# The gate stage in a new order: squares and deviation first on ScalarE, scan inputs one chunk later, variance and squares ahead

## The edit

ScalarE's list of a step is reordered: the squares stay first, the deviation (Ln and Exp of chunk k-1) follows the last tap directly, then come the copies of dt, B and C, now of chunk k-5 instead of k-4, then SiLU of u, then the take-over of the x pair, the gate's tanh, and SiLU of z. On TensorE the variance of chunk k-1 is placed ahead of the x pair of chunk k-2. On GpSimd the sum of squares of chunk k-1 is placed ahead of the gating of chunk k. The store of dt gets its own semaphores and goes one step later.

```diff
--- before.py
+++ after.py
@@ -1286,6 +1286,7 @@
         x4_stored = [sem(f"x4_stored{p}") for p in range(2)]
         z_stored = [sem(f"z_stored{p}") for p in range(2)]
         u_stored = [sem(f"u_stored{p}") for p in range(2)]
+        xd_stored = [sem(f"xd_stored{p}") for p in range(2)]
         bias_ready = sem("bias_ready")
         w_folded = sem("w_folded")
         x4_summed = sem("x4_summed")
@@ -1321,7 +1322,7 @@
         low_ready = sem("low_ready")
         parts_stored = [sem(f"parts_stored{i}") for i in range(PARTS_DEPTH)]
 
-        IN_DMAS, U_DMAS = 5, 3
+        IN_DMAS, U_DMAS = 5, 2
         VTAPS = 16
         loads = [(ln_gb, d["ln3_gb"]), (w_in, d["w_in"]), (cw, d["cw"]), (cb, d["cb"]), (w_x, d["w_x"]), (b_sa, d["b_sa"])]
         x2v, yv, x4v, zv, uv = (d[k].rearrange("b (h p) n -> b p h n", h=2) for k in ("x2", "y", "x4", "sz", "u"))
@@ -1379,8 +1380,12 @@
                 last = L - (k.s * NPX + (lo - 1) * WW)
                 sp.dma_start(d["u_reversed"][:, last - (hi - lo) * WW:last],
                              u_back[p][LANES - P:P, ROWS - hi:ROWS - lo, :].rearrange("c r w -> c (r w)")).then_inc(u_stored[p], DMA)
+
+            def store_xd(k):
+                lo, hi = 1 if k.is_first else 0, 1 if k.is_last else ROWS
+                px = bass.ds(k.s * NPX + (lo - 1) * WW, (hi - lo) * WW)
                 sp.wait_ge(xd_evac, k.c + 1)
-                sp.dma_start(d["dts"][:, b, :, px], xd[p][NBC:NBC + NDT, own]).then_inc(u_stored[p], DMA)
+                sp.dma_start(d["dts"][:, k.b, :, px], xd[k.p][NBC:NBC + NDT, lo * WW:hi * WW]).then_inc(xd_stored[k.p], DMA)
 
             def store_parts(k):
                 lo, hi = 1 if k.is_first else 0, 1 if k.is_last else ROWS
@@ -1399,6 +1404,8 @@
                     store_z(k.back(2))
                 if k.back(5).is_convolved:
                     store_u(k.back(5))
+                if k.back(6).is_convolved:
+                    store_xd(k.back(6))
                 if k.back(7).is_convolved:
                     store_parts(k.back(7))
 
@@ -1421,6 +1428,7 @@
                 sp.wait_ge(x4_stored[p], DMA * OWN // 2)
                 sp.wait_ge(z_stored[p], DMA * OWN // 2)
                 sp.wait_ge(u_stored[p], DMA * U_DMAS * B * (CHUNKS // 2 + 1 - p))
+                sp.wait_ge(xd_stored[p], DMA * B * (CHUNKS // 2 + 1 - p))
             for i in range(PARTS_DEPTH):
                 sp.wait_ge(parts_stored[i], DMA * ((B * (CHUNKS + 1) - 1 - i) // PARTS_DEPTH + 1))
 
@@ -1506,10 +1514,10 @@
                     clear(raw[0][:, :, 2:3, 1:WW + 1])
                 if k.back(4).is_convolved:
                     add_last_tap(k.back(4))
+                if k.back(1).is_real:
+                    sum_squares(k.back(1))
                 if k.is_real:
                     times_gate(k)
-                if k.back(1).is_real:
-                    sum_squares(k.back(1))
                 if k.is_real:
                     add_gated(k)
                 if k.back(5).is_convolved:
@@ -1667,7 +1675,7 @@
             def take_xd(k):
 
                 act.wait_ge(xd_ready, k.c + 1)
-                act.wait_ge(u_stored[k.p], k.c_pairs * U_DMAS * DMA)
+                act.wait_ge(xd_stored[k.p], k.c_pairs * DMA)
                 act.wait_ge(parts_stored[k.c % PARTS_DEPTH], k.c // PARTS_DEPTH * DMA)
                 if k.c >= 2:
                     act.wait_ge(rest_ready, k.c - 1)
@@ -1689,23 +1697,23 @@
                     rows_above(k.back(2))
                 if k.back(3).is_convolved:
                     last_tap(k.back(3))
-                if k.back(2).is_real:
-                    take_x(k.back(2))
                 if k.back(1).is_real:
                     deviation(k.back(1))
                 nc.scalar.preload_act_table_set("silu_and_others")
+                if k.back(5).is_convolved:
+                    take_xd(k.back(5))
+                if k.back(6).is_convolved:
+                    split_mid(k.back(6))
+                if k.back(4).is_convolved:
+                    silu_u(k.back(4))
+                if k.back(2).is_real:
+                    take_x(k.back(2))
                 if k.back(-1).is_real:
                     tanh_of(k.back(-1))
-                if k.back(4).is_convolved:
-                    silu_u(k.back(4))
                 if 0 <= k.back(2).s < OWN:
                     silu_z(k.back(2))
-                if k.back(4).is_convolved:
-                    take_xd(k.back(4))
-                if k.back(5).is_convolved:
-                    split_mid(k.back(5))
-
-            image_loop(act, step, LATE + 1, out=2)
+
+            image_loop(act, step, LATE + 2, out=2)
 
         @block.tensor
         def _(pe):
@@ -1762,10 +1770,10 @@
             def step(k):
                 if k.is_first:
                     sum_taps(k)
+                if k.back(1).is_real:
+                    variance(k.back(1))
                 if k.back(2).is_real:
                     project(k.back(2), (0, 1))
-                if k.back(1).is_real:
-                    variance(k.back(1))
                 if k.back(-1).is_real:
                     sum_taps(k.back(-1))
                 if 0 <= k.back(2).s < OWN:
```

## The computation

```python
gate = jax.nn.sigmoid(conv2d(y4, w_sa, b_sa, padding=1))
x4 = x3 + (y4 * gate)                       # layer 0 ends, x4 is layer 1's x
xn = _ln_cf(x4, ln_w, ln_b)                 # mean and variance over 192 channels
xz = jnp.einsum('dc,bchw->bdhw', in_proj_w, xn)
xc, z = jnp.split(xz, 2, axis=1)
xc = jax.lax.conv_general_dilated(xc, conv_w, (1, 1), 'SAME', feature_group_count=192)
u = jax.nn.silu(xc + conv_b[None, :, None, None])
x_dbl = jnp.einsum('kcd,bkdl->bkcl', x_proj_w, four_orders_of(u))
dts, Bv, Cv = jnp.split(x_dbl, [R, R + N], axis=2)
# later stages: dt, the scans, output norm, times silu(z), output projection, + x4
```

## The kernel as it stood

| what | value |
|---|---|
| time, median of 3 runs | 3297.71 us (3294.03 to 3302.38) |
| profiled execution, slowest core | 3296.32 us, span 3294.5 us |
| busy share of the whole span | VectorE 87%, TensorE matmul 77%, ScalarE 73%, GpSimd 63% |
| the stage: first and last normalized chunk start | 1224.5 and 1670.3 us |
| granted TensorE clock, 1276 to 1432 us (chunks with z) | 1.00 |
| granted TensorE clock, 1510 to 1614 us (chunks without z) | 0.67 to 0.82 |
| centerings of one chunk and the next, with z | 1334.68 and 1348.36 us |
| the same, without z | 1504.04 and 1519.47 us |
| VectorE idle before the normalization, with z / without z | 0.20 us / 1.96 us |
| SiLU of u, both halves (ScalarE) | 1.32 us |
| the three copies of dt, B, C (ScalarE) | 0.58, 0.57 and 0.61 us |
| ScalarE idle before those copies, with z / without z | 0.89 us / 3.79 us |
| 4 matmul records of the x projection of u, with z / without z | 1.94 us / 3.70 us |

### Profiler output for the unedited kernel

How to read it: one execution, slowest core, us unless ns; L and a number is a source line. 1 busy time by engine, 2 the same in 40 slices (tenths; PEclk the granted TensorE clock), 3 DMA queues, 4 the chain that set the end, 5 groups by cost and what they waited for, 6 DMA issues and landing times. The chain is left out here.

```text
span 3294.5 us, 33319 instructions; the slowest of 8 cores (3285.3 to 3294.5 us)
## 1 busy us (share of the span) xinstructions
PE 2538.5 (77%) x8064; PEld 1175.4 (36%) x8064; DVE 2862.4 (87%) x3323; ACT 2411.5 (73%) x3384; POOL 2077.4 (63%) x1461
## 2 busy tenths in 40 slices
PE   7999996399999968876747777776667767767768
PEld 3545444154445432222212222432123444444322
DVE  5999998789999819998878989998789999999968
ACT  5999996266666638987757888886578888888843
POOL 5899986145555447988755667995147555555743
PEclk9999997699999979997769999998789999999989
DMA  3222220334444324643327420003000000000147
GB/s 99 77 73 80 74 70 22 93 97 102 107 109 109 85 69 141 170 136 100 100 57 98 68 44 19 15 15 115 20 14 6 8 7 8 7 7 10 36 106 221
DMA packets 178910, 230.17 MB, mean 70 GB/s; under 512 B 41853, under 2 KB 91581, under 8 KB 176578
## 3 DMA queue, kind: packets, MB, share of 16 engines
q1 hardware_dynamic: 178722, 228.05, 27.1%
HBM read 124.74 MB, written 103.25 MB: 69 GB/s over the span
## 5 line engine op out<-in xcount | busy, mean ns | idle before, releaser
L2145 POOL TENSOR_TENSOR d_hc<-d_h,d_hc 128x512 f32<-128x512 f32 (+2 forms) x384 | 625.8, 1630 | 422.1 <-DVE d_h L2200 382.7
L2200 DVE TENSOR_TENSOR_SCAN d_h<-d_da,d_h,d_b_ps 128x512 f32<-128x512 f32 x680 | 841.2, 1267 | 18.5 <-issue 11.0
L2271 ACT ACTIVATE d_da<-d_dt,d_zero,d_a 128x512 f32<-128x512 f32 x704 | 517.6, 810 | 0.5
L2186 DVE TENSOR_TENSOR d_b_ps<-d_b_ps,d_du 128x1024 f32<-128x1024 f32 x352 | 426.0, 1210 | 71.5 <-PE d_b_ps L2365 55.5
L2405 PE MATMUL d_y_ps<-d_hc,d_ident 128*128 128x256 f32 (+1 forms) x1280 | 467.3, 489 | 11.2 <-POOL d_hc L2145 8.2
L299 POOL TENSOR_TENSOR a_qk<-a_qk,a_prod 128x512 f32<-128x512 f32 x264 | 336.3, 1274 | 51.1 <-ACT a_prod L530 31.9
L2365 PE MATMUL d_b_ps<-d_bcs,d_sel 128*64 128x512 bf16 (+1 forms) x960 | 236.1, 405 | 137.5 <-DVE d_h L2200 136.6
L2126 POOL TENSOR_TENSOR d_du<-d_dt,d_u 128x512 f32<-128x512 f32 x176 | 248.5, 1412 | 141.7 <-ACT d_dt L2262 78.1
L2351 PE MATMUL d_raw_ps<-d_dts,d_w_dt 128*64 128x512 f32 (+1 forms) x480 | 210.2, 678 | 165.1 <-ACT d_dt L2262 144.6
L2282 ACT COPY d_hc<-d_c_ps 128x512 f32<-128x512 f32 (+2 forms) x320 | 239.8, 749 | 99.9 <-PE d_c_ps L2365 99.2
L349 DVE SCALAR_TENSOR_TENSOR a_acc_ps<-a_raw,a_wdw,a_acc_ps 128x512 f32<-128x512 f32 x462 | 309.6, 747 | 0.0
(11 more groups left out here) (228 smaller groups left out, 5235.8 us busy)
## 6 DMA issues: line engine op xcount, KB each, us to landing
b_raw<-v SPq DMA_DIRECT2D x64, 288.0 KB, 6.0
a_x_in<-in_x SPq DMA_DIRECT2D x32, 384.0 KB, 3.8
x<-a_x SPq DMA_DIRECT2D x32, 384.0 KB, 3.0
v<-a_v_raw SPq DMA_DIRECT2D x32, 384.0 KB, 4.3
b_x<-x SPq DMA_DIRECT2D x32, 384.0 KB, 5.1
x<-b_x SPq DMA_DIRECT2D x32, 384.0 KB, 3.1
y<-b_y SPq DMA_DIRECT2D x32, 384.0 KB, 3.0
c_y<-y SPq DMA_DIRECT2D x32, 384.0 KB
```

The source lines that it names most:

```text
L2145: nc.gpsimd.tensor_tensor(c, states, c, ALU.mult).then_inc(hc_ready, 1)
L2186: nc.vector.tensor_tensor(b_ps[:, n], b_ps[:, n], du[x.p][:].unsqueeze(1).broadcast_to([LANES, 2, UNIT]), ALU.mult).then_inc(dbu_ready, 1)
L2200: nc.vector.tensor_tensor_scan(x.run(h[x.p][:, n]), x.run(da[x.p][:, n]), x.run(b_ps[:, n]), initial, ALU.mult, ALU.add).then_inc(scanned, 1)
L2271: nc.scalar.activation(da[x.p][:, n], dt[x.n % DT_DEPTH][:], ACT.Exp, scale=a[:, o:o + 1], bias=zero[:, 0:1]).then_inc(da_ready, 1)
```

## Timing with the edit

Slower: a run takes 0.66% more time than it did.

The changed kernel took 3320.05 us (median of 4) against 3297.4 us of the kernel before in the same comparison: ratio 1.0066, 95% interval 1.0038 to 1.0094. It is slower by about 22 us. Executions in which the cores of a die clearly ran at a lower clock than the rest are left out of the ratios, although a printed median and some wide intervals may still hold one.

What follows compares the result with a forecast made beforehand. VectorE was taken to bound the stage. Plus 41 us in steps with z, minus 26 us in steps without z and plus 1 us in the tail gave plus 16 us, so 3313 us, range 3301 to 3333 us.

Steps and rivals of the forecast that it cites:

- The bound: VectorE bounds the stage: own work about 13.47 us a step, idling 0.20 us of 13.68 in steps with z.
- a new ring in the 16 steps with a z pair: Next centering waits for the mean, behind the z pair, behind ScalarE's late take-over of the x pair: 16.6 us, not 13.68.
- The length of the ring: Steps with z: take-over starts at 10.9 us, first half ends at 11.6, mean ends 4.9 later: about 16.6 us.
- The loss in these steps: Steps with z: about 16.6 us in place of 13.68 us, counted for 14 of 16 steps: plus 41 us.
- this risk: TensorE's clock, granted in full before, falls in the new gaps and the z pair takes longer; no size given.
- The gain in the steps without z: VectorE no longer waits for ScalarE's Exp before normalizing (27.8 us over 15 steps): steps fall to 13.5 us, minus 26 us.
- The tail: End of the stage: one more step of delay adds 1 us or so.
- The sum: Whole kernel: 41 - 26 + 1 = plus 16 us, so 3313 us.
- The rival that the variance at the head of TensorE's list does the harm: Variance, waiting for the sum of squares, delays TensorE's later work; old order would give 3300 us or less; no chance given.

## Looking back

### Why the prediction was right, and which of its terms were mis-sized

In short: the change saved 27 us in the second half of the stage and lost 52 us in the first half. The main cause of the loss is one ScalarE statement, the take-over of the x pair, which now comes late in the list: TensorE's next two pieces of work stand behind it, and VectorE's next step behind those. With this statement alone put early for the first 16 chunks, 38 of the 52 us went away.

A step runs from one centering on VectorE to the next. The x pair and the z pair are the two halves of the input projection on TensorE, 8 matmul records each; they use the same PSUM tiles, so the z pair must wait until ScalarE has taken the x pair over. Only the first 16 chunks have a z pair.

- **The bound: right.** The forecast started from VectorE, with about 13.47 us of own work in a step, idle only where another engine is late. Where nothing is late, a step of the changed kernel is 13.38 to 13.39 us.
- **The main cause: a new ring in the 16 steps with a z pair, right.** The take-over of the x pair moved behind the deviation, the copies of dt, B and C, and SiLU of u on ScalarE; the z pair needs it, and the mean stands behind the z pair on TensorE. The next centering waits for the mean. With only the take-over put early for these 16 chunks, they took 231.4 us in place of 269.4 us, against 217.4 us before, and the kernel took about 3279 us, against about 3296 us for the kernel before on that chip. The 14 us that were left lie in the first four steps and two later ones, and no run separates their cause. With only the mean put ahead of the z pair it took 3299.15 us, since SiLU of z and the squares close a second, shorter ring (14.79 us).
- Each engine takes its list in order, and that makes the ring: the mean's input lay ready for 7.1 us. By the Trainium skill, page "PSUM — Partial Sum Buffer", section "Engine vs sequencer instructions", the queues of ScalarE, VectorE and GpSimd are strictly first in, first out, and matmuls start and finish in program order; the trace agrees, as the mean started at 1360.33 us, behind the z pair that had started at 1355.15 us.
- **The length of the ring: right at the full clock.** Forecast 16.6 us, measured 16.33 us.
- **The loss in these steps was undersized: 41 us forecast, 52.0 us measured.** Of the excess, 8.5 us are TensorE's clock: five of the 16 steps were 18.03 us, 1.70 us longer, because the z pair took 5.34 us and not 3.65 us. The forecast named this risk but put no price on it. Another 5 us came in the first five steps, which together grew by 14.0 us (from 67.3 to 81.3 us), where three times 2.9 us had been counted, on the ground that the first few lack copies and SiLU. They were long even so: the x pair there took 4.61 to 6.07 us, and ScalarE waited 5 times for it, 5.0 us in all. That the even steps came out at 16.33 us and not at 16.6 us gave about 3 us back.
- **The gain in the steps without z: right.** Forecast 26 us, measured 27.0 us: 15.43 us fell to 13.39 us. The reason was told too simply, as the squares no longer standing behind the copies. With only the copies one chunk later, at the end of ScalarE's list, the kernel took 3356.21 us. With the full change but the x pair taken early, these steps were 14.89 to 16.65 us from the third on, so the gain needs a take-over so late that a slow x pair (5.90 us) is ready by then. With only the variance back behind the x pair, most of the gain stayed (13.39 to 14.31 us a step). That the copies must stand ahead of SiLU fits these times but was not shown by itself, and neither was what the new order on GpSimd gives.
- **The tail: wrong sign.** Forecast 1 us longer for one more step of delay, measured 4.9 us shorter. From the end of the last convolution to the last split of B and C it is 13.6 us (1729.01 to 1742.62) against 16.5 us (1705.04 to 1721.52), because ScalarE no longer waits 3.79 us for an x projection ahead of SiLU of the next chunk. The remaining 2 us lie before that: the wait for Exp ahead of the last normalization, 1.98 us, is gone too.
- **The sum.** +41 - 26 + 1 was forecast, +52.0 - 27.0 - 4.9 + 0.7 = +20.8 us was measured in the stage, and 22 us in the whole. The total is nearer than its terms: the loss was 11 us too small, and the tail, wrong by 5.9 us the other way, took back half of that by luck.
- The rival that the variance at the head of TensorE's list does the harm is out: with the old order put back the kernel took 3361.05 us, 41 us more.

### What to carry to other kernels

When engines run one software pipeline, a reordering is priced by its rings: follow each wait from one centering (or whatever paces the kernel) to the next, through every list in order, and the longest such ring is the step. A statement that unblocks another engine belongs early where that engine has long work behind it, and late where its input is slow; if a loop has two kinds of steps, it can stand in different places in each. A small matmul that paces the next step should not stand behind a large one that waits.

### What was not expected of the hardware

TensorE's granted clock fell in the steps with z, where it had been full. In the 156 us from 1276 to 1432 us it was 1.00 before and 0.90 after. The two levels are 1.2 and 2.4 GHz. By the Trainium skill, page "TensorE: Matmul & The Clock Gate", section "What's actually happening", the throttled state is the default and activity releases it. The trace agrees: in the first steps of the stage, where TensorE still has few instructions, the two records of the variance took 2.02 us, and at 1347.06 us they took 1.10 us.

Steps of two kinds took turns, not quite regularly, though their instructions are the same. In one kind the z pair took 5.34 us and the x pair 3.60 us, in the other the z pair took 3.65 us and the x pair 5.29 us. It looks as if the idle time ahead of the z pair decided this, as it was 2.70 us before the slow one and 0.99 us before the fast one. But that difference of 1.7 us is just the slow x pair, which ends later. With the mean ahead of the z pair, the z pair took 5.34 us in some steps and 3.65 us in others, with 0.8 us of idle time ahead of it each time; with TensorE's old order it took 5.51 to 7.10 us, behind 5.42 us of idle time each, once the steps ran evenly. So the idle time just ahead of the z pair does not tell its clock, and what picks the one or the other stays open.

What the low clock costs depends on what it hits. In the z pair, which is in the ring, it cost 1.7 us a step; in the x pair, which ScalarE takes late anyway, it cost nothing, and neither did it in the steps of 13.39 us at a granted clock of 0.83 from 1497 to 1684 us. With the early take-over for the chunks with z, the clock was 0.98 from 1290 to 1440 us, against 0.91 in the changed kernel.
